# New order of work on all engines of a graph attention layer, with test halves and products moved between ScalarE and VectorE

## What was changed

It gives every engine's list a new order and changes who does some pieces. VectorE makes 10 of the 32 test halves instead of 6, five of them of the second pair of blocks; ScalarE makes the products of 10 quads instead of 5; quads 2 and 3 of h are copied by VectorE, quad 0 by ScalarE; from quad 4 on, instead of quad 6, h alternates between two banks. The loads of `ident` and of `x` stand elsewhere among those of the adjacency. TensorE waits for the piece of xT that it reads, ScalarE's `exp_negative` waits until the buffer it writes has been read, and `products` waits for the exponentials. The second half of every list, left out here, is reordered in the same manner: on TensorE the last `stats`, number 31, stands ahead of `main(2, 4, 1)` instead of `main(2, 0, 1)`.

```diff
@@ -45,12 +45,12 @@
 COL_S, COL_D, COL_Z, COL_BIG, COL_NEG = range(NW)
 
 
-H_ON_ACT = (1, 2, 3, 4, 5, 6, 7, 8, 9, 10, 11, 12, 13, 14, 15)
-PRODUCTS_ON_ACT = (2, 5, 7, 9, 12)
-
-H_FOUR = 6
-
-DVE_HALVES = (3, 4, 6, 8, 10, 13)
+H_ON_ACT = (0, 1, 4, 5, 6, 7, 8, 9, 10, 11, 12, 13, 14, 15)
+PRODUCTS_ON_ACT = (4, 5, 7, 8, 9, 10, 11, 12, 14, 15)
+
+H_FOUR = 4
+
+DVE_HALVES = (2, 3, 4, 9, 12, 23, 24, 25, 28, 29)
 
 THR = 1e-4
 SLOPE = 0.2
@@ -328,11 +328,13 @@
             sp.dma_start(W_sb[:], W).then_inc(w_loaded, 16)
             for q in range(1, 8):
                 load_x(q)
+            for k in range(0, 9):
+                load_adj(k)
             sp.dma_start(id_sb[:], ident).then_inc(id_loaded, 16)
-            for k in range(0, 20):
+            for k in range(9, 17):
                 load_adj(k)
             sp.dma_start(xN[:], x.rearrange("(t p) f -> p t f", p=P)).then_inc(xb_loaded, 16)
-            for k in range(20, 32):
+            for k in range(17, 32):
                 load_adj(k)
             for j in range(OWN):
...
@@ -366,6 +369,8 @@
             def group_h(p):
                 if p == 0:
                     pe.wait_ge(w_loaded, 16)
+                if p % 2 == 0:
+                    pe.wait_ge(xT_loaded[p // 2], 16)
 
                 wait_copies(pe, last_h((h_bank_no(p),), p))
                 for c in range(QUAD):
...
@@ -457,95 +462,95 @@
...
             rows_of_d(7)
             group_h(4)
             rows_of_s(1)
-            for k in range(0, 3):
+            for k in range(5, 8):
+                group_h(k)
+            stats(0)
+            for k in range(8, 11):
+                group_h(k)
+            stats(1)
+            stats(2)
+            group_h(11)
+            group_h(12)
+            for k in range(3, 8):
                 stats(k)
-            group_h(5)
-            stats(3)
-            group_h(6)
-            group_h(7)
-            stats(4)
-            group_h(8)
-            stats(5)
-            group_h(9)
-            group_h(10)
-            stats(6)
-            for k in range(11, 14):
-                group_h(k)
-            stats(7)
+            sums_to_rows(0)
+            group_h(13)
+            stats(8)
+            threshold(0)
             group_h(14)
-            sums_to_rows(0)
-            stats(8)
+            group_h(15)
+            main_unit(0, 0)
+            main(0, 1, 0)
             stats(9)
-            group_h(15)
-            threshold(0)
-            for k in range(10, 13):
+            main(0, 1, 1)
+            main(0, 2, 0)
+            stats(10)
+            main(0, 2, 1)
+            main(0, 3, 0)
+            stats(11)
+            main(0, 3, 1)
+            stats(12)
+            main_unit(0, 4)
+            for k in range(13, 16):
                 stats(k)
-            main_unit(0, 0)
-            main_unit(0, 1)
-            main_unit(0, 2)
-            main_unit(0, 3)
...
@@ -618,6 +623,8 @@
                 act.wait_ge(y_made, j + 1)
                 nc.scalar.activation(En[:, j % RING, :], Y[:, j % RING, :], ACT.Relu, scale=-1.0).then_inc(neg_made, 1)
                 act.wait_ge(neg_made, j + 1)
+
+                wait(act, r2_made, j + 1 - RING)
                 nc.scalar.activation(Ex[:, j % RING, :], En[:, j % RING, :], ACT.Exp, scale=-1.0).then_inc(ex_ready, 1)
 
             def above_unit(n, u):
...
@@ -634,98 +641,125 @@
...
-            for k in range(0, 3):
-                test_upper(k)
+            test_upper(0)
+            test_upper(1)
+            copy_h(0)
             test_upper(5)
+            test_upper(6)
+            copy_h(1)
             test_upper(7)
-            test_upper(9)
+            test_upper(8)
+            test_upper(10)
+            node_exps()
+            for k in range(4, 7):
+                copy_h(k)
             test_upper(11)
-            test_upper(12)
-            test_upper(14)
-            node_exps()
-            test_upper(15)
-            for k in range(1, 7):
-                copy_h(k)
-            row_exps()
-            test_upper(16)
             copy_h(7)
             copy_h(8)
-            test_upper(17)
+            test_upper(13)
             copy_h(9)
             copy_h(10)
-            test_upper(18)
+            test_upper(14)
+            test_upper(15)
             copy_h(11)
-            test_upper(19)
+            copy_sums(0)
+            row_exps()
             copy_h(12)
+            log_mantissa(0)
+            test_upper(16)
             copy_h(13)
-            copy_sums(0)
-            test_upper(20)
-            copy_h(14)
-            test_upper(21)
-            copy_h(15)
-            log_mantissa(0)
-            test_upper(22)
             above_unit(0, 0)
             above_unit(0, 1)
             above_unit(0, 2)
             above_unit(0, 3)
-            above_unit(0, 4)
-            above_unit(0, 5)
-            above_unit(0, 6)
-            above_unit(0, 7)
...
@@ -949,232 +984,235 @@
...
             turn_d(0)
-            copy_h(0)
+            copy_s(0)
             turn_d(1)
+            test_upper(2)
             turn_d(2)
-            copy_s(0)
+            test_upper(3)
             turn_d(3)
-            test_upper(3)
+            turn_d(4)
             test_upper(4)
-            turn_d(4)
-            test_upper(6)
+            copy_h(2)
             turn_d(5)
+            test_upper(9)
             turn_d(6)
-            test_upper(8)
             turn_d(7)
-            test_upper(10)
+            copy_h(3)
             top_of_d()
             valid_masks(0)
-            test_upper(13)
+            arguments()
             branch_masks(0)
-            arguments()
+            test_upper(12)
             valid_masks(1)
+            products(0)
+            weights_of_sums()
             valid_masks(2)
-            weights_of_sums()
+            products(1)
             branch_masks(1)
+            valid_masks(3)
+            lows(0)
+            lows(1)
             branch_masks(2)
-            valid_masks(3)
-            products(0)
+            valid_masks(4)
             branch_masks(3)
-            lows(0)
-            valid_masks(4)
+            products(2)
+            products(3)
             valid_masks(5)
             branch_masks(4)
             branch_masks(5)
-            products(1)
-            products(3)
-            lows(1)
+            valid_masks(6)
+            branch_masks(6)
+            valid_masks(7)
+            branch_masks(7)
+            copy_s(1)
+            valid_masks(8)
+            branch_masks(8)
+            row_factors(0)
+            row_thresholds(0)
+            valid_masks(9)
             lows(2)
-            products(4)
-            valid_masks(6)
+            products(6)
             lows(3)
-            branch_masks(6)
+            cut_masks(0)
+            cut_lower_masks(0)
...
-            lows(6)
-            valid_masks(7)
-            valid_masks(8)
-            branch_masks(7)
-            branch_masks(8)
-            valid_masks(9)
-            products(8)
-            branch_masks(9)
-            lows(7)
-            row_factors(0)
-            lows(8)
-            row_thresholds(0)
-            for k in range(10, 13):
-                valid_masks(k)
-            for k in range(10, 13):
...
-            cut_masks(0)
-            lows(9)
-            cut_lower_masks(0)
...
```

More of the change, by code:

```diff
@@ L349, in rows_of_s @@
             def rows_of_s(half):
+                pe.wait_ge(xT_loaded[0], 16)
                 if half == 1:
@@ L459, in _ @@
             rows_of_s(0)
+            rows_of_s_again()
+            rows_of_d(1)
             group_h(0)
-            rows_of_d(1)
             rows_of_d(2)
-            rows_of_s_again()
+            group_h(1)
             rows_of_d(3)
-            group_h(1)
             rows_of_d(4)
@@ L468, in _ @@
             rows_of_d(5)
+            group_h(3)
             rows_of_d(6)
-            group_h(3)
             rows_of_d(7)
@@ L497, in _ @@
-            main_unit(0, 0)
-            main_unit(0, 1)
-            main_unit(0, 2)
-            main_unit(0, 3)
[L501 to L505, removed]
+            main(0, 1, 1)
[8 more added lines that the diff above has]
+            for k in range(13, 16):
+                stats(k)
@@ L506, in _ @@
             main(0, 5, 0)
             sums_to_rows(1)
+            main(0, 5, 1)
             stats(16)
-            main(0, 5, 1)
-            main(0, 6, 0)
             stats(17)
             threshold(1)
+            main_unit(0, 6)
+            main(0, 7, 0)
             stats(18)
-            main(0, 6, 1)
-            main_unit(0, 7)
+            main(0, 7, 1)
+            main_unit(1, 0)
+            main_unit(1, 1)
+            main_unit(1, 2)
             stats(19)
-            main_unit(1, 0)
+            main_unit(1, 3)
@@ L518, in _ @@
+            main_unit(1, 4)
             stats(20)
             stats(21)
-            main_unit(1, 1)
-            main_unit(1, 2)
-            main_unit(1, 3)
+            main(1, 5, 0)
```

(360 more changed lines are left out.)

## What the kernel has to compute

```python
h = input @ W                                    # 8192 x 128, float32
e = leaky_relu((h[:M] @ a_src)[:, None] + (h @ a_dst)[None, :], negative_slope=0.2)
valid = (adj[:M] > 0) & (h.sum(axis=1) != 0)[None, :]
att = softmax(where(valid, e, -1e9), axis=1)
att = where(valid, att, 0.0)
L = valid.sum(axis=1)
top = att.max(axis=1)
attention = where(att >= 1e-4, att, 0.0) * L[:, None]
attention = where((top > 1e-4)[:, None], attention, 0.0)
h_prime = attention @ h
out = elu(h[:M] + h_prime)
x = layernorm(x + out)
```

## Where the time went without the edit

| | |
|---|---|
| time, median of 3 runs | 227.12 us (227.07 to 227.85) |
| profiled execution | 227.19 us, span 225.3 us on the slowest core (218.6 to 225.3) |
| TensorE (PE) busy | 170.5 us, 76% |
| VectorE (DVE) busy | 167.6 us, 74% |
| ScalarE (ACT) busy | 178.4 us, 79% |
| GpSimd (POOL) busy | 14.1 us, 6% |
| the chain of work that ended last | DVE 32%, PE 31%, DMA 19%, issue 9%, ACT 7% |
| read from HBM | 38.47 MB |

### Profiler output for the unedited kernel

The page is one execution under the profiler, slowest core; times in us unless marked ns, Lnnn a source line. Parts: engine busy times, 40 slices in busy tenths (PEclk is TensorE's granted clock), DMA queues, the critical chain, the costliest instruction groups (busy, mean ns, idle before and its releaser), DMA issues.

```text
span 225.3 us, 4615 instructions; the slowest of 8 cores (218.6 to 225.3 us)
## 1 busy us (share of the span) xinstructions
PE 170.5 (76%) x1752; PEld 137.3 (61%) x1752; DVE 167.6 (74%) x346; ACT 178.4 (79%) x439; POOL 14.1 (6%) x29
## 2 busy tenths in 40 slices
PE   1598206493591389998599966998899999999980
PEld 0245104382570268877268755887688898888870
DVE  0179999899997799967999589789996325843044
ACT  2099998979889999987599948978889969997011
POOL 7000200000000000000000001400011000300002
PEclk9999956969769569999769999999999999999997
DMA  3999969995198980089986999938200000000000
GB/s 51 309 308 334 317 212 265 313 291 180 70 236 320 247 314 7 0 275 301 291 322 191 265 310 304 390 113 281 74 0 25 1 0 4 12 16 0 0 3 23
DMA packets 8550, 39.29 MB, mean 174 GB/s; under 512 B 976, under 2 KB 3408, under 8 KB 4432
## 3 DMA queue, kind: packets, MB, share of 16 engines
q1 hardware_dynamic: 8528, 39.00, 54.5%
HBM read 38.47 MB, written 0.52 MB: 173 GB/s over the span
## 4 chain that ended last, share of the span: by engine, by line
DVE 32%; PE 31%; DMA 19%; issue 9%; ACT 7%; SPq 0%; POOLq 0%; DVEq 0%; POOL 0%; ACTq 0%
PE acc L444 26%; DMA adj<-adj 16%; DVE V L750 7%; DVE WBD L804 5%; DVE C L768 4%; ACT xT_all L576 4%; DVE WBD L796 4%; DMA xT_all<-xT 3%; DVE C L849 2%; DVE C L776 2%; PE stat L392 2%; ACT above L589 1%; DVE T L857 1%; DVE xT_all L776 1%; PE rows L362 1%
## 5 line engine op out<-in xcount | busy, mean ns | idle before, releaser
L444 PE MATMUL acc<-WBD,T 128*128 128x256 bf16 x512 | 115.2, 276 | 0.0
L589 ACT ACTIVATE above<-rows,tab 128x256 fp8e4<-128x256 f32 x256 | 95.4, 657 | 5.7 <-PE rows L423 5.7
L444 PE MATMUL acc<-WBD,C 128*128 128x256 bf16 x256 | 59.3, 280 | 3.0 <-DVE T L857 2.1
L444 PE MATMUL acc<-WBD,xT_all 128*128 128x256 bf16 x256 | 56.1, 273 | 0.0
L444 PEld LDWEIGHTS acc<-WBD,T 128*128 128x128 fp8e5 x512 | 50.7, 99 | 6.2
L750 DVE TENSOR_SCALAR V<-adj 128x2048 uint8<-128x2048 int32 x32 | 38.8, 1223 | 11.2 <-DMA adj<-adj 10.5
L392 PE MATMUL stat<-V,WS 128*32 128x256 fp8e5 x256 | 15.3, 323 | 32.4 <-DVE C L776 15.4
L576 ACT ACTIVATE xT_all<-rows,tab 128x512 fp8e4<-128x512 f32 x64 | 39.6, 822 | 0.0
L444 PEld LDWEIGHTS acc<-WBD,C 128*128 128x128 fp8e5 x256 | 25.7, 100 | 9.9 <-DVE T L857 2.4
L576 ACT ACTIVATE C<-rows,tab 128x512 fp8e4<-128x512 f32 x40 | 23.6, 832 | 9.1 <-PE rows L353 9.1
L392 PEld LDWEIGHTS stat<-V,WS 128*32 128x32 bf16 x256 | 5.3, 104 | 38.7 <-DVE C L776 16.4
(11 more groups left out here) (93 smaller groups left out, 155.5 us busy)
## 6 DMA issues: line engine op xcount, KB each, us to landing
adj<-adj SPq DMA_DIRECT2D x32, 1024.0 KB, 8.8
xT_all<-xT SPq DMA_DIRECT2D x8, 512.0 KB, 10.6
xN<-x SPq DMA_DIRECT2D x1, 512.0 KB, 12.8
out<-xN SPq DMA_DIRECT2D x8, 64.0 KB, 1.6
accS<-WT SPq DMA_DIRECT2D x1, 64.0 KB, 1.8
W_sb<-W SPq DMA_DIRECT2D x1, 64.0 KB, 6.0
id_sb<-ident SPq DMA_DIRECT2D x1, 64.0 KB, 13.2
a_sb<-a_cols SPq DMA_DIRECT2D x1, 1.0 KB, 2.1
```

The lines of the kernel that those rows point to most:

```text
L444: last = nc.tensor.matmul(acc_of(j)[:, side * 2 * F:(side + 1) * 2 * F], masks[:, i, t * P:(t + 1) * P].bitcast(fp8e5), moving[:, c, side, :],
L589: last = nc.scalar.activation(by_chunk(above[:, k % NA], k)[:, i, :].bitcast(fp8), thr[n][:, 0:BLOCKS[n]], ACT.Relu, scale=-BIG, bias=tab[ ...
```

## Measured

Faster: a run takes 5.0% less time than it did.

The changed kernel takes 216.0 us (median of 4 runs, 215.49 to 216.47) against 227.24 before: a ratio of 0.9501, 95% interval 0.9472 to 0.9529, about 11.2 us faster. Its profiled execution took 215.92 us with a span of 214.0 us on the slowest core (209.7 to 214.0). Before, the cores' spans lay between 218.6 and 225.3.

What follows compares the result with a forecast made beforehand. TensorE's queue of main products was taken as the bound. A start 9 us earlier (72) plus 140 us behind it gave 212 against 219, so 7 us off 227.1: 220.0 us, range 213 to 227.

Steps and rivals of the forecast that it cites:

- the bound from the first product to the last: TensorE's queue of main products: 1,024 matmuls need 112 us of the 138 us from first to last.
- The start of the main products: First main product on TensorE: expected at about 72 us instead of about 81, 9 us earlier.
- the term for what else was taken off VectorE and ScalarE ahead of the start: Ahead of the start: ScalarE 5 us less; VectorE one quad of products and five conversions fewer, given no time.
- a lighter ScalarE (5 us less): ScalarE ahead of its first threshold test: upper tests 11.8 us less, quads of products 6.8 us more, 5 us less.
- 10 us on the first cut: VectorE's first cut moves behind adjacency test 9 instead of 12: three loads fewer at about 3.3 us each.
- a wait of 11.11 us for a load: Chain ahead of the first cut: it waited 11.11 us for a load that landed at 75.1.
- An earlier start counts almost in full: Main products on TensorE: an earlier start reaches the end almost whole, if the middle doesn't wait more.
- The middle: From first to last main product: 140 us instead of 138, with most waits kept and four more sums, about 3 us.
- ScalarE's load behind the start grows only a little: ScalarE after the first main product: two quads of products and one half more, so the middle keeps most waits.
- The way to the slow side: Two h banks tie TensorE to ScalarE, sums of units 3 to 7 come late, start later: 231 us; slower, chance 0.10.

Runs made afterwards that it cites:

- the last two ratios: New kernel with five halves back on ScalarE, ratio 1.0000, and with five quads of products back on VectorE, 0.9724; both against 225.85 us of the kernel before.

## Afterwards

### Why the prediction was right in the time and wrong in some of its steps

**The main cause of the 11.2 us.** The row thresholds of block 0 ("threshold 0", the two small transposes by which TensorE spreads them) came 11.3 us earlier, at 59.2 us instead of 70.5 on the slowest cores (58.1 instead of 69.8 on the mean of eight). What follows took as long as before: from there to the end of the last main product 148.3 us after and 148.4 before on the slowest cores. Threshold 0 came early because VectorE's list ahead of the sums of units 0 to 7 had lost work that nothing needed yet, low parts of h above all. With five low parts and one quad of products put back there, an estimated 7.1 us of work (5 x 1.2 + 1.1), threshold 0 came 5.8 us later and the last product 5.9 us later. That is half of the 11.7 us on the mean. The other half wasn't taken apart; fewer tests and products on VectorE, a shorter ScalarE list and TensorE's order of h and sums all changed in that stretch.

**What let the gain survive.** The earlier threshold was bought in part by putting off six upper tests of the second pair of blocks, 17 to 22, which ScalarE used to do ahead of its threshold tests. From 60 us on ScalarE has no idle time for 50 us. Five other halves of that pair went to VectorE. With those five alone back on ScalarE the kernel took 225.98 us, as long as before: block 1 grew by 11.7 us, and the halves are 11.6 us of ScalarE. ScalarE, in return, makes more of the products. With five quads of products back on VectorE the kernel took 219.46 us, about 5 us more by the ratios, with VectorE busy for 49.46 of 50 us. So the terms aren't a sum: the new lists up to the end of block 0 with the old rest took 229.61 us, the mirror image 229.02 us, both over 1% slower than the kernel before.

The Trainium skill, in "Perfetto Trace Analysis", section "Optimizing Scalar/DVE Operations", says that some operations can be performed by either engine, and that with VectorE saturated it may make sense to move some of its work to ScalarE. The runs agree for the products: back on a VectorE that was busy for 49.46 of 50 us, they cost 5 us. But ScalarE was full too, and with the products on it and the five halves as well the whole gain was gone (225.98 us).

**TensorE's main products bound the end.** The prediction took them as the bound from the first product to the last. That held from the thresholds of block 2 on: from there to the last product every kernel took 65.2 to 68.1 us on every core. Ahead of them ScalarE's queue set the pace: it was busy for 50.00 of the 50 us from 60 to 110 on the slowest core, and from threshold 0 to threshold 1 all eight cores took 41.1 to 41.2 us.

**The start of the main products was forecast 9 us earlier, and came 15.3 us earlier** (65.25 us against 80.51). The step that failed is the term for what else was taken off VectorE and ScalarE ahead of the start: the forecast named a lighter ScalarE (5 us less) and VectorE, and added nothing for them. It put 10 us on the first cut, which no longer stands behind adjacency tests 10 to 12 and their loads. On the mean of the cores the start moved by 14.6 us (78.66 to 64.02). With the cut alone put back behind those tests it came 8.1 us later, so that term was near. With five low parts and one quad of products alone put back on VectorE ahead of threshold 0 it came 6.1 us later, and that is the term the forecast left at nothing. Read at threshold 0 the split looks different, on the slowest cores 11.3 us up to it and 4.0 us from it to the first product (10.0 to 6.0), for an earlier threshold helps the first product only if its cut comes earlier too.

The prediction read a wait of 11.11 us for a load out of the chain. Most of it was time of a load during which VectorE worked. In these 11.11 us, from 63.99 to 75.10, VectorE was idle for 2.4 us. VectorE's timeline before:

```profile
72.74 1.23 DVE L750 TENSOR_SCALAR V<-adj 128x2048 uint8<-128x2048 int32 x1 [1.18 <-DMA adj<-adj]
75.20 1.23 DVE L750 TENSOR_SCALAR V<-adj 128x2048 uint8<-128x2048 int32 x1 [1.23 <-DMA adj<-adj]
```

**"An earlier start counts almost in full" was wrong.** With the first cut alone put back behind those tests, the first main product came 8.6 us later, the last only 4.6 us later, and the kernel took 219.91 us, 4.7 more by the ratios. ScalarE goes on with its tests for three units, as many as it has buffers, and then waits 3.27 us for the cut. So only part of the delay reaches the next threshold (on the mean, block 0 46.4 us instead of 41.2, block 1 38.7 instead of 39.3).

**The middle was forecast 2 us longer, first to last product, and was 3.9 longer** (142.2 against 138.3 us). The forecast gave as a reason that ScalarE's load behind the start grows only a little. It counted the five halves as VectorE's without a price for that; back on ScalarE they made block 1 11.7 us longer.

**The sum.** Forecast 7 us off, 220.0; measured 216.0, inside 213 to 227. A start sized 6 us too small and a middle sized 2 us too small leave 4, the whole difference. That the forecast came within 4 us is in part luck: two misses of opposite sign, and a share of the gain that hung on a move of halves without a term of its own.

**The way to the slow side**, that the two banks of h and the late sums of units 3 to 7 bring the start behind the old one, didn't come about. TensorE ran the sums of units 3 to 6 without a gap at 49.0 to 52.6 us, and those of unit 7 came at 52.6, ten us earlier than before (62.3).

### What to carry to other kernels

Find the marks that every stage must pass (here the thresholds of each block) and read their times in both traces: they show in which stage a change gains and where it would be lost, which an idle gap in the chain does not. Work that nobody needs yet, standing ahead of such a mark in an in-order queue, can cost most of its length at the end; 7.1 us of it cost 5.9 here. When an engine has no idle time left, test each move of work together with what it displaces: parts that were worth nothing or less alone made 11 us together.

### What the runs showed of the hardware

Neighbouring cores don't run alike. In the profiled run before, the pairs of cores 0 and 1, 2 and 3, 4 and 5, 6 and 7 each have one that is 2.4 to 5.7 us longer (220.5 and 225.3, 219.5 and 224.5, 224.6 and 222.2, 218.6 and 224.3). In the twelve executions of the kernel before that the last two ratios rest on, the two cores of every pair lay 1.7 to 8.6 us apart, and which of them was the longer changed from one to the next. The stretch from threshold 0 to 1, where VectorE waits for loads, took 36.1 to 41.1 us before, depending on the core (VectorE's waits for loads in it were 1.2 us on core 0 and 6.2 us on core 1); after, where ScalarE's queue sets it, 41.1 to 41.2 on all eight. The kernel before was therefore faster than the new one in that stretch on its lucky cores; the time counts the unlucky ones. The Trainium skill, in "Trainium Kernel Development and Optimization", section "NeuronCore Architecture", lists 24 GiB of HBM per pair of cores. That pairs are what differs would fit with it; no run here took a core's neighbour away, so the reason for the pairs wasn't shown. Why the old front with the new rest met longer waits for loads on four cores, one of each pair (block 0 up to 46.5 us), wasn't separated either.

An upper test of four chunks took 2.31 us on ScalarE and 1.67 us on VectorE, so each moved half frees more on one than it costs on the other. The chain of waits after has both:

```profile
86.30 2.31 ACT xT_all L581 x4
112.36 1.67 DVE xT_all L802 x4
```

By the Trainium skill, "ScalarE: Activation LUTs", section "What ACT_TABLE_LOAD costs", an activation whose bias is a pointer operand takes 280 ns and 0.833 ns an element, with 93 ns of overlap back to back. That makes an estimate of 2.45 us for four of 512 elements; the trace has 2.31, 6% less, and decides.
